# Another order of GpSimd's remainders in two stages of a two-layer adaptive FFN kernel

## The chip, the cores and the metric

The kernel runs on one core of a Trainium2 chip. The metric is the device time of one execution in microseconds, the median of several runs. The engines are named as the profile names them: PE (TensorE's matmuls; PEld is its weight load), DVE (VectorE), ACT (ScalarE), POOL (GpSimd), SP (SyncE, which issues most DMAs).

## The reference

64 samples of 32 rows by 512 columns pass two layers. In each, a small operation conditioned on a vector per sample mixes the rows, and an FFN with low-rank experts, of which each row keeps two, is added to the input:

```python
x = x + L0_ffn(L0_cond(x, cond_128, ...), gate_w, base_w, base_b, lora_A, lora_B)
x = x + L1_ffn(L1_cond(x, cond_128, conv_weight, c_weight, fside_S_0), router_w, A, B)

# L0_cond: att = softmax(mlp(cond)); agg_w = att . weight (8 kernels); out[o,h] = agg_w[o,i] x[i,h] + agg_b[o]
# L0_ffn : top-2 of 8 gates, softmax; out = x base_w' + base_b + 2 * sum_e w_e (x A_e') B_e'
# L1_cond: grouped 1-D convolution over the 512 columns, 9 taps, 4 groups of 8 rows; + context + bias
# L1_ffn : top-2 of 4 gates, softmax; out = 4 * sum_e w_e (x A_e') B_e'
```

## The kernel before

The 2048 rows are 16 tiles of 128; four tiles make a group, and there are G = 4 groups of 512 rows. All five engines run one program each, whose order is written out by hand, and they meet only through counting semaphores: an engine's instruction waits until a count is reached, and everything behind it on that engine waits too.

To keep fp32 precision, each operand of a matmul is split in a rounded part and a remainder: `xTh`/`xTl` (the input), `x1Th`/`x1Tl` (the sum after layer 0), `xsh`/`xsl` (sums of even and odd columns of it), `zh`/`zl` (layer 1's projections before the convolution). ACT makes the rounded parts (functions named `..._high`), POOL or DVE the remainders (`..._low`). A product takes three matmuls: high by high, high by low, low by high (`hi_lo`, L1099 to L1101).

The stages of the loops with index i = 1 and 2 work on three groups at once: group p = i - 1 passes its convolution and its layer 1, group i its layer 1 projection's operands, and group n = i + 1 its layer 0. PE's order in such a stage is

- `make_y(i)` (layer 0's result of group i), then `project(p, t)` for four tiles (which uses `x1Tl` and `xsl` of group p and gives the three parts S, U, V of a tile's z);
- `x_first(n, 0)`, `x_first(n, 1)` (24 matmuls on `xTh`, `xTl` of group n), `taps(p)` (27 matmuls on `zh`, `zl`, the convolution), `x_first(n, 2)`, `x_first(n, 3)`, `x_base(n, 0)`, `turn_mw(p)` (transposes the weighted rows `mw`, which the profile calls `late`), and then the rest of group n's layer 0 and `experts1(p, c)`.

`taps(p)` begins with

```python
for ready, odd, ks in ((ze_lo, False, range(QE)), (zo_lo, True, range(QE, TAPS))):
    pe.wait_ge(ready, TG * (p + 1))
```

so it waits until the even parts of all four z tiles of group p have their remainders, then for the odd parts. DVE's `z_full(p, t)` adds S to U and to V and writes one tile's even and odd part into `zf`, which has room for two tiles (it shares the memory of `outb`); it therefore waits for the remainders of tile t - 2. ACT's `z_high(p, t)` rounds them, and POOL's `z_low(p, t)` (L376 even part, 128x340; L380 odd part, 128x272) makes the remainders. ACT's `x1_high(i, t)` comes behind `z_high(p, t)`, as soon as `project(p, t)` has left `x1Th`. POOL's `x1_low(i, t)` (L387, 128x512) has to be done before `project(i, t)` in the next stage. POOL's `x_low(n, c)` (L371) gives `xTl` of chunk c, which `x_first(n, 0)` uses first. `context(g)` (L364) and `bias_rows(g)` (L359) are small products of POOL; `bias_rows(n)` shares memory with `xs` and waits for the last `xsl` of group i. DVE, behind `z_full(p, 3)`, makes the sums of group i (L920, 128x256) and their remainders (L788), eight operations with both inputs in SBUF, and then `route1(p)`, the gates of layer 1, whose last instruction is `mw` (L892); `mix_late` (L807) is a 128x512 product of DVE between the `z_full` of stage 1.

The order of POOL in stages 1 and 2 is that of the loop in the diff below; stage 3 (the `else` branch) and the first stage stand outside it. In stage 1, POOL's last two `x1_low` come behind `bias_rows(2)` and behind a wait for `mw_ok`, which `route1(0)` gives.

Of the kernel before, what the change touches and what calls it, by code (L numbers as in the profile page):

```python
# [12 lines left out]
G = 4  # L13
TG = 4
C = 32
BT = P // C
D = 512
DC = D // P
# [26 lines left out]
def two_layer_mixer(nc: bass.Bass, xT, early, wrep, lgw, wT, wrow, lbT, az, tapw, b1T, side, out):  # L45
    with ExitStack() as ctx:
# [3 lines left out]
        def sem(name):  # L50
            return ctx.enter_context(nc.semaphore(name))
# [108 lines left out]
        def x_parts(g):  # L160
            return (xTh, xTl) if g else (x1Th, x1Tl)
# [53 lines left out]
        def lg_cols(t):  # L215
# [12 lines left out]
        attb_mm, attl_ok, attT_mm, attT_ok, prod_ok, agg_ok, mix_ok, mixb_mm, mixb_ok, obc_ok, obc_hi, obc_lo = (  # L228
            sem(n) for n in ("attb_mm", "attl_ok", "attT_mm", "attT_ok", "prod_ok", "agg_ok", "mix_ok",
                             "mixb_mm", "mixb_ok", "obc_ok", "obc_hi", "obc_lo"))  # L230
# [3 lines left out]
        lgt_ok, lgsum_mm, lgsum_ok, azt_ok, wsum_ok, brow_mm, xb_ok, ctx_mm, ctx_ok, pjsum_mm, pjsum_ok, pj_ctx_ok = (  # L234
            sem(n) for n in ("lgt_ok", "lgsum_mm", "lgsum_ok", "azt_ok", "wsum_ok", "brow_mm", "xb_ok", "ctx_mm", "ctx_ok",
                             "pjsum_mm", "pjsum_ok", "pj_ctx_ok"))
# [13 lines left out]
        pj_mm, pj_ok, gate1_step, dif1_ok, ex1_ok, mw_ok, mwT_mm, mwT_hi, mwT_lo, d_mm, out_ok = (  # L250
            sem(n) for n in ("pj_mm", "pj_ok", "gate1_step", "dif1_ok", "ex1_ok", "mw_ok",
                             "mwT_mm", "mwT_hi", "mwT_lo", "d_mm", "out_ok"))
# [21 lines left out]
        def x1_part(i, n):  # L274
            hi, lo = x1_parts(i)
            if i < G - 1:
                return x1T[:, i % 2, :, cols(n)], hi[:, :, cols(n)], lo[:, :, cols(n)]
            return x1T[:, i % 2, n, :], hi[:, n, :], lo[:, n, :]
# [59 lines left out]
        def _(pool):  # L338
# [14 lines left out]
            def bias_rows(g):  # L353
                if g == 1:
                    pool.wait_ge(obc_lo, 1)
                elif g:
                    pool.wait_ge(xs_lo, TG * g)
                b0 = g * TG * BT
                nc.gpsimd.tensor_tensor(obc, attT[:, b0:b0 + TG * BT].unsqueeze(2).to_broadcast([K0, TG * BT, C]),  # L359
                                        early_s[0:K0, A_MB:A_MB + C].unsqueeze(1).to_broadcast([K0, TG * BT, C]),  # L360
                                        ALU.mult).then_inc(obc_ok, 1)

            def context(g):
                nc.gpsimd.tensor_tensor(pj_ctx[:, :, :], pj_sum[:, :].unsqueeze(1).to_broadcast([P, TG, PJ]),  # L364
                                        ctxbias[:, TG * g:TG * (g + 1)].unsqueeze(2).to_broadcast([P, TG, PJ]),
                                        ALU.mult).then_inc(pj_ctx_ok, 1)

            def x_low(g, c):
                pool.wait_ge(x_hi, DC * g + c + 1)
                hi, lo = x_parts(g)  # L370
                nc.gpsimd.tensor_tensor(lo[:, c, :], xT_s[:, g % 2, c, :], hi[:, c, :].bitcast(F32),  # L371
                                        ALU.subtract).then_inc(x_lo, 1)

            def z_low(p, t):
                pool.wait_ge(ze_hi, TG * p + t + 1)
                nc.gpsimd.tensor_tensor(zl[:, t, 0:QE, :].rearrange("p k e -> p (k e)"), zf[:, t % 2, 0:NE],  # L376
                                        zh[:, t, 0:QE, :].bitcast(F32).rearrange("p k e -> p (k e)"),
                                        ALU.subtract).then_inc(ze_lo, 1)
                pool.wait_ge(zo_hi, TG * p + t + 1)
                nc.gpsimd.tensor_tensor(zl[:, t, QE:TAPS, :].rearrange("p k e -> p (k e)"), zf[:, t % 2, NE:NE + NO],  # L380
                                        zh[:, t, QE:TAPS, :].bitcast(F32).rearrange("p k e -> p (k e)"),
                                        ALU.subtract).then_inc(zo_lo, 1)

            def x1_low(i, n):
                pool.wait_ge(x1_hi, TG * i + n + 1)
                full, hi, lo = x1_part(i, n)
                nc.gpsimd.tensor_tensor(lo, full, hi.bitcast(F32), ALU.subtract).then_inc(x1_lo, 1)  # L387
# [65 lines left out]
                sums_low(t)  # L453
            for i in range(1, G):
                p, n = i - 1, i + 1
                if i == 1:
                    x_low(n, 0)
                    x_low(n, 1)
                    z_low(p, 0)
                    x_low(n, 2)  # L460
                    z_low(p, 1)
                    x_low(n, 3)
                    z_low(p, 2)
                    z_low(p, 3)
                    pool.wait_ge(ctx_ok, 1)
                    pool.wait_ge(pjsum_ok, 1)
                    pool.wait_ge(mix_ok, BT * (G - 1))
                    context(0)
                    x1_low(i, 0)
                    x1_low(i, 1)  # L470
                    bias_rows(n)

                    pool.wait_ge(mw_ok, 1)
                    x1_low(i, 2)
                    x1_low(i, 3)
                elif n < G:
                    for c in range(DC):
                        x_low(n, c)
                    z_low(p, 0)
                    x1_low(i, 0)  # L480
                    z_low(p, 1)
                    x1_low(i, 1)
                    z_low(p, 2)
                    z_low(p, 3)
                    x1_low(i, 2)
                    x1_low(i, 3)
                    bias_rows(n)
                else:
                    for c in range(DC):
                        x1_low(i, c)  # L490
                    for t in range(TG):
                        z_low(p, t)
                if i < G - 1:
                    pool.wait_ge(pj_ok, i)
                    context(i)
# [1018 lines left out]
```

## Time and profile before

| | |
|---|---|
| median of 3 runs | 176.58 us (176.37 to 177.42) |
| profiled execution | 177.42 us |
| its span, first to last instruction | 175.7 us |
| PE busy | 169.9 us, 97% |
| DVE, ACT, POOL busy | 125.4, 87.1, 94.2 us |

The profiled execution is one of the three runs, the longest. Its time is 1.7 us more than its span; all the rows below are in microseconds from the start of that span. Shares are of the span. Matmuls overlap in the pipeline, so the step from one start to the next says how long one takes, not the duration in its row.

### The profile page before, as it was taken

The page shows a single profiled execution, that of the slowest core. Times are in us where ns is not written, and L with a number is a line of the kernel's source. Part 1 is how long each engine was busy: PE and PEld are TensorE (multiplying, and loading weights), DVE is VectorE, ACT ScalarE, POOL GpSimd, SP SyncE. Part 2 cuts the span into 40 slices and gives each one's busy share as a digit, 9 for nine tenths or more (in the row PEclk, how much of TensorE's full clock was granted, in tenths as well). Part 3 has the DMA queues.
Part 4 walks back from the last instruction along what each step waited for, and adds up shares of the span by engine and source line. Part 5 has one row for each costly group of instructions (what it writes and reads, how often), then busy time and mean ns, then how long its engine had stood idle before and what let it go on. Part 6 is the DMA issues. An engine that isn't in the chain of part 4 may idle for free.

```text
span 175.7 us, 3106 instructions
## 1 busy us (share of the span) xinstructions
PE 169.9 (97%) x1098; PEld 159.1 (91%) x1098; DVE 125.4 (71%) x259; ACT 87.1 (50%) x204; POOL 94.2 (54%) x98
## 2 busy tenths in 40 slices
PE   7999999999999999999999999999999999999990
PEld 7878889999899999998899999999899999999880
DVE  6479199689963559998997336998997954367660
ACT  3864659886453477624251367332315463235231
POOL 8420507999199899936119199730006695066000
PEclk9999999999999999999999999999999999999999
DMA  5999500524001500000032000000041000000336
GB/s 176 237 332 393 202 0 0 194 69 164 14 0 60 168 16 0 4 0 0 0 134 111 0 0 0 4 2 0 15 167 60 0 0 4 2 0 0 122 121 239
DMA packets 7215, 13.21 MB, mean 75 GB/s; under 512 B 800, under 2 KB 1696, under 8 KB 7200
## 3 DMA queue, kind: packets, MB, share of 16 engines
q1 hardware_dynamic: 6768, 12.62, 21.1%
q10 hardware_dynamic: 432, 0.39, 0.7%
q8 instruction: 9, 0.15, 0.4%
q14 instruction: 6, 0.05, 0.1%
HBM read 8.82 MB, written 4.19 MB: 74 GB/s over the span
## 4 chain that ended last, share of the span: by engine, by line
PE 90%; DVE 4%; ACT 2%; issue 1%; POOL 0%; ACTq 0%; DVEq 0%; POOLq 0%
PE ps L1099 21%; PE ps L1101 20%; PE ps L1100 20%; PE ps L1191 8%; PE ps L1092 3%; PE ps L1112 3%; PE ps L1129 2%; PE ps L1288 2%; PE ps L1289 2%; DVE xsl L788 1%; PE ps L1172 1%; PE ps L1300 1%; DVE xs L920 1%; PE ps L1203 1%; PE ps L1330 1%
## 5 line engine op out<-in xcount | busy, mean ns | idle before, releaser
L1099 PE MATMUL ps<-xw_h,xTh 128*128 128x264 f32 (+1 forms) x96 | 30.6, 318 | 0.0
L1100 PE MATMUL ps<-xw_l,xTh 128*128 128x264 f32 (+1 forms) x96 | 29.9, 311 | 0.0
L1101 PE MATMUL ps<-xw_h,xTl 128*128 128x264 f32 (+1 forms) x96 | 29.8, 311 | 0.0
L371 POOL TENSOR_TENSOR xTl<-xT_s,xTh 128x512 fp32r<-128x512 f32 x12 | 15.7, 1333 | 21.1 <-ACT xTh L513 15.7
L376 POOL TENSOR_TENSOR zl<-outb,zh 128x340 fp32r<-128x340 f32 x15 | 15.1, 1007 | 14.9 <-ACT zh L548 7.9
L868 DVE TENSOR_TENSOR outb<-ps,s_sb 128x340 f32<-128x340 f32 x16 | 8.2, 510 | 14.5 <-PE ps L1101 10.8
L1099 PEld LDWEIGHTS ps<-xw_h,xTh 128*128 128x128 f32 x96 | 18.1, 188 | 0.3 <-issue 0.2
L1100 PEld LDWEIGHTS ps<-xw_l,xTh 128*128 128x128 f32 x96 | 18.1, 188 | 0.1
L1101 PEld LDWEIGHTS ps<-xw_h,xTl 128*128 128x128 f32 x96 | 18.1, 188 | 0.0
L1191 PEld LDWEIGHTS ps<-mixT,xp 128*128 128x128 f32 x128 | 16.7, 191 | 1.4 <-DVE x1T L855 0.2
L387 POOL TENSOR_TENSOR x1Tl<-x1T,x1Th 128x512 fp32r<-128x512 f32 x12 | 16.5, 1388 | 2.3 <-DVE late L892 2.3
L855 DVE SCALAR_TENSOR_TENSOR x1T<-ps,side_s,xT_s 128x512 f32<-128x512 f32 x16 | 12.0, 749 | 7.4 <-PE ps L1101 7.2
L1191 PE MATMUL ps<-mixT,xp 128*128 128x128 f32 x128 | 17.1, 276 | 0.0
L548 ACT ACTIVATE zh<-outb 128x340 fp32r<-128x340 f32 x16 | 7.8, 489 | 17.1 <-DVE outb L868 12.4
L387 POOL TENSOR_TENSOR xTl<-x1T,xTh 128x512 fp32r<-128x512 f32 x4 | 6.0, 1502 | 16.6 <-ACT xTh L571 16.5
L849 DVE SCALAR_TENSOR_TENSOR xT_s<-ps,sum_w,xT_s 128x512 f32<-128x512 f32 x16 | 11.6, 742 | 1.5 <-PE ps L1203 1.5
L380 POOL TENSOR_TENSOR zl<-outb,zh 128x272 fp32r<-128x272 f32 x15 | 12.0, 798 | 0.0
L536 ACT ACTIVATE xp<-ps 128x384 f32<-128x384 f32 x12 | 5.8, 490 | 9.7 <-PE ps L1101 9.6
L556 ACT ACTIVATE ex<-dif 128x32 f32<-128x32 f32 (+1 forms) x8 | 1.8, 222 | 17.5 <-DVE dif L771 17.5
L542 ACT ACTIVATE s_sb<-ps 128x340 f32<-128x340 f32 x16 | 7.1, 443 | 6.6 <-PE ps L1101 6.4
L576 ACT ACTIVATE xsh<-xs 128x256 fp32r<-128x256 f32 x12 | 5.0, 417 | 10.0 <-DVE xs L920 5.7
L871 DVE TENSOR_TENSOR outb<-ps,s_sb 128x272 f32<-128x272 f32 x16 | 7.0, 440 | 2.1 <-PE ps L1101 1.9
(232 smaller groups left out, 519.2 us busy)
## 6 DMA issues: line engine op xcount, KB each, us to landing
xT_s<-in_xT_dram SPq DMA_DIRECT2D x16, 256.0 KB, 4.5
out_dram<-outb SPq DMA_DIRECT2D x12, 256.0 KB, 2.3
x1T<-in_wT_dram SPq DMA_DIRECT2D x4, 256.0 KB, 6.8
outb<-in_wrow_dram SPq DMA_DIRECT2D x4, 256.0 KB, 8.1
x1T<-in_az_dram SPq DMA_DIRECT2D x1, 680.0 KB, 9.4
outb<-in_tapw_dram SPq DMA_DIRECT2D x1, 576.0 KB, 3.8
out_dram<-x1T SPq DMA_DIRECT2D x2, 256.0 KB, 2.4
lgw_s<-in_lgw_dram SPq DMA_DIRECT2D x1, 272.0 KB, 3.4
```

Of the source, the lines that this page charges most:

```text
L371: nc.gpsimd.tensor_tensor(lo[:, c, :], xT_s[:, g % 2, c, :], hi[:, c, :].bitcast(F32), ALU.subtract).then_inc(x_lo, 1)
L376: nc.gpsimd.tensor_tensor(zl[:, t, 0:QE, :].rearrange("p k e -> p (k e)"), zf[:, t % 2, 0:NE], zh[:, t, 0:QE, :].bitcast(F32).rearrange("p ...
L380: nc.gpsimd.tensor_tensor(zl[:, t, QE:TAPS, :].rearrange("p k e -> p (k e)"), zf[:, t % 2, NE:NE + NO], zh[:, t, QE:TAPS, :].bitcast(F32). ...
L387: nc.gpsimd.tensor_tensor(lo, full, hi.bitcast(F32), ALU.subtract).then_inc(x1_lo, 1)
L548: nc.scalar.activation(zh[:, t, 0:QE, :].rearrange("p k e -> p (k e)"), zf[:, t % 2, 0:NE], ACT.Copy).then_inc(ze_hi, 1)
L849: nc.vector.scalar_tensor_tensor(out=xT_s[:, i % 2, c, :], in0=ps[:, BROW[i], :], scalar=sum_w[:, c:c + 1], in1=xT_s[:, i % 2, c, :], op0= ...
L855: nc.vector.scalar_tensor_tensor(out=x1T[:, i % 2, c, :], in0=ps[:, Y[c], :], scalar=side_s[:, S_BB + c:S_BB + c + 1], in1=xT_s[:, i % 2, ...
L868: nc.vector.tensor_tensor(zf[:, t % 2, 0:NE], ps[:, ring(t, "U"), 0:NE], s_sb[:, t % 2, :], ALU.add).then_inc(ze_ok, 1)
L1099: nc.tensor.matmul(dst, sh, mh, start=start and c == 0, stop=False)
L1100: nc.tensor.matmul(dst, sh, ml, start=False, stop=False)
L1101: last = nc.tensor.matmul(dst, sl, mh, start=False, stop=stop and c == n - 1)
L1191: nc.tensor.matmul(ps[:, Y[c], cols(t)], p0[:, t, cols(c)], mixer(i, t), start=t == 0, stop=False)
```

## The change

The two branches for i = 1 and for i = 2 become one. In both stages POOL now has: `x_low(n, 0..1)`, `z_low(p, 0)`, `x_low(n, 2..3)`, then for each tile t `z_low(p, t)` (from t = 1) followed by `x1_low(i, t)`. In stage 1 `context(0)` with its three waits stands between `z_low(0, 2)` and `x1_low(1, 2)`, the wait for `mw_ok` is gone, and `bias_rows(2)` comes last.

```diff
             for i in range(1, G):
                 p, n = i - 1, i + 1
-                if i == 1:
+                if n < G:
                     x_low(n, 0)
                     x_low(n, 1)
                     z_low(p, 0)
                     x_low(n, 2)
-                    z_low(p, 1)
                     x_low(n, 3)
-                    z_low(p, 2)
-                    z_low(p, 3)
-                    pool.wait_ge(ctx_ok, 1)
-                    pool.wait_ge(pjsum_ok, 1)
-                    pool.wait_ge(mix_ok, BT * (G - 1))
-                    context(0)
-                    x1_low(i, 0)
-                    x1_low(i, 1)
-                    bias_rows(n)
-
-                    pool.wait_ge(mw_ok, 1)
-                    x1_low(i, 2)
-                    x1_low(i, 3)
-                elif n < G:
-                    for c in range(DC):
-                        x_low(n, c)
-                    z_low(p, 0)
-                    x1_low(i, 0)
-                    z_low(p, 1)
-                    x1_low(i, 1)
-                    z_low(p, 2)
-                    z_low(p, 3)
-                    x1_low(i, 2)
-                    x1_low(i, 3)
+                    for t in range(TG):
+                        if t:
+                            z_low(p, t)
+                        if i == 1 and t == 2:
+                            pool.wait_ge(ctx_ok, 1)
+                            pool.wait_ge(pjsum_ok, 1)
+                            pool.wait_ge(mix_ok, BT * (G - 1))
+                            context(0)
+                        x1_low(i, t)
                     bias_rows(n)
                 else:
```

No other engine's instructions change, nor what POOL computes.

POOL's rows of stage 1 before, from `x_low(2, 2)` on (L371 is `x_low`, L376 and L380 the two halves of `z_low`, L364 `context`, L387 `x1_low`, L359 `bias_rows`):

```order
L371 TENSOR_TENSOR xTl<-xT_s,xTh 128x512
L376 TENSOR_TENSOR zl<-outb,zh 128x340
L380 TENSOR_TENSOR zl<-outb,zh 128x272
L371 TENSOR_TENSOR xTl<-xT_s,xTh 128x512
L376 TENSOR_TENSOR zl<-outb,zh 128x340
L380 TENSOR_TENSOR zl<-outb,zh 128x272
L376 TENSOR_TENSOR zl<-outb,zh 128x340
L380 TENSOR_TENSOR zl<-outb,zh 128x272
L364 TENSOR_TENSOR late<-pj_sum,ctxbias 128x272
L387 TENSOR_TENSOR x1Tl<-x1T,x1Th 128x4x128 x2
L359 TENSOR_TENSOR xs<-attT,early_s 8x512
L387 TENSOR_TENSOR x1Tl<-x1T,x1Th 128x4x128 x2
```

POOL's rows from the same place in the changed kernel:

```order
L371 TENSOR_TENSOR xTl<-xT_s,xTh 128x512 x2
L387 TENSOR_TENSOR x1Tl<-x1T,x1Th 128x4x128
L376 TENSOR_TENSOR zl<-outb,zh 128x340
L380 TENSOR_TENSOR zl<-outb,zh 128x272
L387 TENSOR_TENSOR x1Tl<-x1T,x1Th 128x4x128
L376 TENSOR_TENSOR zl<-outb,zh 128x340
L380 TENSOR_TENSOR zl<-outb,zh 128x272
L364 TENSOR_TENSOR late<-pj_sum,ctxbias 128x272
L387 TENSOR_TENSOR x1Tl<-x1T,x1Th 128x4x128
L376 TENSOR_TENSOR zl<-outb,zh 128x340
L380 TENSOR_TENSOR zl<-outb,zh 128x272
L387 TENSOR_TENSOR x1Tl<-x1T,x1Th 128x4x128
```

Three `x1_low` and `context(0)` now stand ahead of the fourth `z_low` of the group (the last L376 of each piece).

The same engine in stage 2, before, from the four `x_low(3, c)` to the end of the fourth `z_low`:

```order
L371 TENSOR_TENSOR xTl<-xT_s,xTh 128x512 x4
L376 TENSOR_TENSOR zl<-outb,zh 128x340
L380 TENSOR_TENSOR zl<-outb,zh 128x272
L387 TENSOR_TENSOR x1Tl<-x1T,x1Th 128x4x128
L376 TENSOR_TENSOR zl<-outb,zh 128x340
L380 TENSOR_TENSOR zl<-outb,zh 128x272
L387 TENSOR_TENSOR x1Tl<-x1T,x1Th 128x4x128
L376 TENSOR_TENSOR zl<-outb,zh 128x340
L380 TENSOR_TENSOR zl<-outb,zh 128x272
L376 TENSOR_TENSOR zl<-outb,zh 128x340
L380 TENSOR_TENSOR zl<-outb,zh 128x272
```

And in the changed kernel, down to the second `z_low`; from there on the rows are those of the changed stage 1 without `context`:

```order
L371 TENSOR_TENSOR xTl<-xT_s,xTh 128x512 x2
L376 TENSOR_TENSOR zl<-outb,zh 128x340
L380 TENSOR_TENSOR zl<-outb,zh 128x272
L371 TENSOR_TENSOR xTl<-xT_s,xTh 128x512 x2
L387 TENSOR_TENSOR x1Tl<-x1T,x1Th 128x4x128
L376 TENSOR_TENSOR zl<-outb,zh 128x340
L380 TENSOR_TENSOR zl<-outb,zh 128x272
```

Two `x_low` went behind the first `z_low`, and a third `x1_low` ahead of the fourth.

## Rows read from the trace of the kernel before

**Rows 1.** The page: span, PE's busy time, granted clock in 40 slices.

```profile
span 175.7 us, 3106 instructions
...
PE 169.9 (97%) x1098; PEld 159.1 (91%) x1098; DVE 125.4 (71%) x259; ACT 87.1 (50%) x204; POOL 94.2 (54%) x98
...
PEclk9999999999999999999999999999999999999999
```

**Rows 2.** Waits of PE after its first matmul: total us, times, longest us.

```profile
PE ps L1264 <- DVE late L892: 0.2, 1, 0.2
```

**Rows 3.** POOL's timeline, stage 1: start us, us, engine line op count [idle before].

```profile
63.65 1.29 POOL L371 TENSOR_TENSOR xTl<-xT_s,xTh 128x512 fp32r<-128x512 f32 x1
...
67.77 1.37 POOL L376 TENSOR_TENSOR zl<-outb,zh 128x340 fp32r<-128x340 f32 x1
69.09 0.77 POOL L380 TENSOR_TENSOR zl<-outb,zh 128x272 fp32r<-128x272 f32 x1
69.83 0.92 POOL L376 TENSOR_TENSOR zl<-outb,zh 128x340 fp32r<-128x340 f32 x1
70.70 0.96 POOL L380 TENSOR_TENSOR zl<-outb,zh 128x272 fp32r<-128x272 f32 x1
71.62 0.82 POOL L364 TENSOR_TENSOR late<-pj_sum,ctxbias 128x272 f32<-128x272 f32 x1
...
80.41 3.03 POOL L387 TENSOR_TENSOR x1Tl<-x1T,x1Th 128x512 fp32r<-128x512 f32 x2 [2.27 <-DVE late L892]
```

**Rows 4.** PE's timeline, stage 1: first and last of 27 tap matmuls, before `turn_mw(0)`.

```profile
71.65 0.29 PE L1099 MATMUL ps<-zh,tap_h 128*128 128x272 f32 x1
...
74.92 0.29 PE L1101 MATMUL ps<-zh,tap_l 128*128 128x272 f32 x1
...
79.88 0.34 PE L1101 MATMUL ps<-xw_h,xTl 128*128 128x384 f32 x1
80.38 0.44 PE L1264 MATMUL ps<-ident,late 128*128 128x128 f32 x2 [0.16 <-DVE late L892]
```

**Rows 5.** DVE's timeline, stage 1: `mix_late`, `z_full(0, 3)`, sums, `route1(0)`.

```profile
66.70 1.66 DVE L807 TENSOR_TENSOR above<-att_last,wrep_s 128x512 f32<-128x512 f32 x1
68.28 0.50 DVE L868 TENSOR_TENSOR outb<-ps,s_sb 128x340 f32<-128x340 f32 x1
...
70.01 1.93 DVE L920 TENSOR_TENSOR xs<-x1T 128x256 f32<-128x256 f32 x2
...
75.68 0.43 DVE L920 TENSOR_TENSOR xs<-x1T 128x256 f32<-128x256 f32 x1
...
76.93 0.43 DVE L879 TENSOR_TENSOR late<-ps,late 128x272 f32<-128x272 f32 x1
```

**Rows 6.** POOL's timeline, stage 2.

```profile
91.61 5.02 POOL L371 TENSOR_TENSOR xTl<-xT_s,xTh 128x512 fp32r<-128x512 f32 x4 [7.57 <-ACT xTh L513]
100.39 0.92 POOL L376 TENSOR_TENSOR zl<-outb,zh 128x340 fp32r<-128x340 f32 x1 [3.76 <-ACT zh L548]
...
103.25 0.93 POOL L376 TENSOR_TENSOR zl<-outb,zh 128x340 fp32r<-128x340 f32 x1
104.13 0.77 POOL L380 TENSOR_TENSOR zl<-outb,zh 128x272 fp32r<-128x272 f32 x1
104.86 1.30 POOL L387 TENSOR_TENSOR x1Tl<-x1T,x1Th 128x512 fp32r<-128x512 f32 x1
106.11 0.93 POOL L376 TENSOR_TENSOR zl<-outb,zh 128x340 fp32r<-128x340 f32 x1
...
115.91 0.63 POOL L364 TENSOR_TENSOR late<-pj_sum,ctxbias 128x272 f32<-128x272 f32 x1
```

**Rows 7.** PE's timeline, stage 2: last of `x_first`, first tap matmul, `turn_mw(1)`.

```profile
110.37 0.28 PE L1101 MATMUL ps<-xw_h,xTl 128*128 128x264 f32 x1
110.49 0.29 PE L1099 MATMUL ps<-zh,tap_h 128*128 128x272 f32 x1
...
118.90 0.38 PE L1264 MATMUL ps<-ident,late 128*128 128x128 f32 x2
```

## The prediction

> **What bounds the kernel now.** I read the page's first two parts first. TensorE (PE) is busy 169.9 of 175.7 us, VectorE (DVE) 71%, GpSimd (POOL) 54%, and the granted clock is full in every slice [rows 1]. So the program is as long as PE's list of matmuls, and anything that makes PE wait adds to it one for one. The list of PE's waits then shows how little it waits today: between its first and last matmul only 0.2 us, for the weighted rows `late` that DVE makes in `route1` [rows 2]. The remaining idle time of PE lies before its first matmul and after its last.
>
> The change touches POOL's order alone. POOL has idle time, so its total doesn't matter. What matters is when single results of it are ready. Three things ask for POOL's results here: PE's `project` for `x1Tl`, PE's `taps(p)` for all four `zl` tiles of the group before; DVE's `z_full(p, t)` for `zl` of tile t-2, since the buffer `zf` has two places. `taps(p)` waits for `ze_lo` at 4(p+1), which is counted up by the even half of the fourth `z_low`. I therefore take the order of POOL's rows and ask when that fourth even half ends.
>
> **Stage i=1 today.** The fourth even half starts at 69.83 and ends at 70.75, the odd half at 71.66 [rows 3]. PE starts `taps(0)` at 71.65 without idling, 0.9 us after the even half, and works on it until 75.05 (27 matmuls, 3.4 us) [rows 4]. The cover is thus 0.9 us. The two `x1_low(1, 2..3)` stand behind the wait for `mw_ok` and run from 80.41 [rows 3]. Their user, `project(1, t)`, stands behind `turn_mw(0)`, the rest of `x_base` and `make_y(2)` in PE's order, so nobody waits for them today, and nobody gains if they come earlier.
>
> **Stage i=1 after.** Up to 63.65, where `x_low(2, 2)` starts, POOL's order is the same. Between that moment and the end of the fourth even half there now stand: two `x_low`, `x1_low(1,0)`, `z_low` 1, `x1_low(1,1)`, `z_low` 2, `context(0)`, `x1_low(1,2)`, and the even half itself. So three `x1_low` and `context(0)` have been put ahead of it. I price by POOL's step from start to start where nothing disturbs it: an `x_low` 1.255 us (5.02 for four), a z half 0.88 (103.25 to 104.13) and 0.73 (104.13 to 104.86), an `x1_low` 1.25 (104.86 to 106.11) [rows 6]. `context` takes 0.63, the duration of its undisturbed run at 115.91 [rows 6]. The sum is 2.51 + 1.25 + 1.61 + 1.25 + 1.61 + 0.63 + 1.25 + 0.92 = 11.0 us, where the last term is the even half's own duration, so the even half ends at 74.7 if nothing disturbs POOL. That is the lower end: a PE wait of 74.7 - 71.65 = 3.0 us.
>
> POOL is disturbed, though. Where DVE runs an operation with both inputs in SBUF, POOL's step gets longer: the even half of 67.77 takes 1.32 to the next start at 69.09 instead of 0.88, just when the 512-wide product of L807 (begun 66.70, 1.66 us) is at work [rows 3, 5]; this stands in the new order too, +0.44. The 256-wide sums and remainders of DVE that begin at 70.01 are smaller: the odd half at 70.70 has a step of 0.92 instead of 0.73, +0.19 [rows 3, 5]. In the new order four of these eight DVE operations (two `sums`, one `sums_low`, a third `sums`) fall ahead of the end of the fourth even half: +0.72 at 0.18 each. That puts the end at 74.7 + 0.44 + 0.72 = 75.85, and the PE wait at **4.2 us**. I take this value because those rows are the same operations in the same place. The upper end: if five of them fell ahead of it and each held POOL for the whole 0.43 us that such a sum takes undisturbed (75.68, POOL idle) [rows 5], 74.7 + 0.44 + 2.15 = 77.3, a wait of 5.6 us. As to a rule: the Trainium skill, page "SBUF — State Buffer", section "Who interferes with whom", says that a DVE instruction with two SBUF inputs and a GpSimd instruction that reads SBUF hold the shared port in turn, for the whole instruction. By that rule the four DVE operations would cost their full length and the wait would be 4 x (0.43 - 0.18) = 1.0 us longer than I take; the trace agrees in direction, its 0.19 is smaller.
>
> The other clients in this stage. `z_full(0, 3)` on DVE needs `z_low` 1, which now ends at about 69.5 (63.65 + 2.51 + 1.25 + 1.61 + 0.44) instead of before 67.77; it stood at 68.28 [rows 5], so DVE shifts by 1.2 us, and with it the sums behind it. ACT's `z_high(0, 3)` and `mix_place(3)` shift alike. That costs nothing: `route1(0)` began at 76.93 [rows 5], and it now cannot begin before PE's taps end, 75.9 + 3.4 = 79.3. DVE's last sum is due at about 79.0. `bias_rows(2)` and `context(1)` follow POOL's last `x1_low`, at about 78.2 and behind DVE's last remainder; the first's user, ACT's `bias_high`, stands behind the exponential inside `route1(0)` anyway. From 79.3, `route1` has 3.4 us of work (76.93 to PE's start at 80.38), while PE has `x_first(2, 2..3)` and `x_base(2, 0)` ahead of `turn_mw(0)`, 75.05 to 80.06, 5.0 us. So the small wait of today, 80.38 less 80.06 (the last start 79.88 and its 0.18 step), **0.3 us, goes away** [rows 4]. What is late next on PE is nothing that I can find: every later signal is made by engines that PE releases, so they all move with it.
>
> **Stage i=2 after.** The order changed here too: `z_low(1, 0)` stands ahead of `x_low(3, 2..3)`, and three `x1_low(2, t)` instead of two stand ahead of the fourth z tile. Today all four `x_low` run from 91.61 for 5.02 us and then POOL idles 3.76 us until `zh` comes at 100.39 [rows 6]. Two of the `x_low` leave that idle time and go behind 100.39, where POOL has no room: that is the real loss here. From 100.39: 1.61 + 2.51 + 1.25 + 1.61 + 1.25 + 1.61 + 1.25 + 0.92 = 12.0, the fourth even half ends at 112.4, against PE's start of `taps(1)` at 110.49 [rows 7]: 1.9 us at least. With the same four DVE sums at 0.18, 113.1, a wait of **2.6 us**; the upper end, five at 0.43, is 4.1. `x_low(3, 3)` is ready at 104.5, and its user `x_first(3, 0)` starts 24 matmuls of 0.12 us ahead of the taps, at 107.6 [rows 7], so that user waits for nothing. `turn_mw(1)` had no wait here (118.90, no idle) [rows 7], so nothing is given back. Stage i=3 and the end of the program keep their order.
>
> **The sum.** 4.2 + 2.6 - 0.3 = +6.5 us. The profiled execution has a span of 175.7 and a time of 177.4, so it would be 182.2 and 183.9; put on the median of the runs, 176.6 + 6.5 = **183.1 us**. With the lower ends, 3.0 + 1.9 - 0.3 = +4.6, 181.2. With the upper ends, 5.6 + 4.1 - 0.3 = +9.4, 186.0.
>
> **Rivals.** (1) *The clock falls.* PE would stand still for some 4 us in one piece. No row of this trace shows such a pause after the first matmul, and none shows a clock below full. If the grant dropped to the lower of its levels (1.2 of 2.4 GHz) in the first pause and stayed there for the length of one taps block, 3.4 us of work would take 6.8: 183.1 + 3.4 = 186.5. For it speaks the length of the pause; against it, that the pause is short and matmuls are dense around it. The Trainium skill, page "TensorE: Matmul & The Clock Gate", section "HAM oscillation — how this bites in real kernels", has pauses of this kind end in a cold PE; the time by it would be that of this rival. (2) *Only one pause.* If `x_low(3, 2)` and `x_low(3, 3)` found room before `zh` comes, or POOL did its part of stage 2 faster than the rows have it by 1.9 us and more, that stage would be free: 176.6 + 4.2 - 0.3 = 180.5. It would need POOL to save 1.9 of 12.0 us with no idle in it; I see no row for it. The same time would come if two of the three `x1_low` that went ahead cost nothing. (3) *Faster.* What the change relieves is the stretch 80.41 to 83.40, where two `x1_low` stand beside DVE's route work. If the fourth even half still came before 71.65, PE would lose its 0.3 us wait and DVE would pass its route undisturbed, worth at most 0.44 us by the disturbance found above for one operation: 176.6 - 0.7 = 175.9. It decides from the point where the 11.0 us of POOL's work fit into 8.0; that is ruled out unless the steps of POOL are far from serial. (4) *No change.* If PE could go on with later matmuls while `taps` waits, the pause would be filled: 176.6. PE's instructions follow in order behind their waits, so I give it little.
>
> **How the numbers follow.** My forecast, two pauses of the size above, 0.72; rival 1, 0.17; rival 2, 0.06; rival 3, 0.02; rival 4, 0.03. The range runs from the lower ends, 181.0, to rival 1, 186.5. About 1% is what a measurement of this kernel can tell from no change. Faster by over that 0.02, within it 0.03, slower 0.95.
>
> **What the changed profile would show.** In PE's waits two new entries for the first matmul of `taps` (L1083 to L1085 in the new numbering), about 4.2 and 2.6 us long, released by POOL's `zl` of L376; between them no new wait, and none for `late`. In POOL's timeline the fourth even half ends near 75.9, and in stage 2 near 2.6 us after PE is ready. PE's busy time stays 170 us, or is longer by a few us if rival 1 is true, with a slice of PEclk under 9. I am wrong in size if the DVE operations hold POOL much more or less than 0.18 us each, and wrong in kind if PE fills its pause.

## The result, and the profile after

The changed kernel takes 185.8 us (median of six, five of them between 184.8 and 186.0, one 190.0), the kernel before 176.4 in the same comparison: a ratio of 1.051, interval 1.047 to 1.055. Runs over 1.5% above the fastest of their kernel are left out of all ratios and intervals here, and where too few stay no ratio is given. It is slower by 9.4 us. The forecast was 183.1; 185.8 lies in the range, near the time of rival 1. The profiled execution has a span of 183.2 us. The page of after, its part 1, the granted clock by slices, and the chain by engine, against [rows 1]:

```profile
span 183.2 us, 3105 instructions
...
PE 170.4 (93%) x1098; PEld 159.7 (87%) x1098; DVE 123.8 (68%) x259; ACT 87.1 (48%) x204; POOL 94.9 (52%) x98
...
PEclk9999999999999999699999999879999999999999
...
PE 78%; POOL 15%; ACT 2%; DVE 2%; issue 1%; ACTq 0%; DVEq 0%; POOLq 0%
```

POOL's work is as long as before, 94.9 against 94.2 us. It is now 15% of the chain that ended last, and two places have a clock below full. The waits of PE in after, against [rows 2]:

```profile
PE ps L1083 <- POOL zl L376: 6.7, 2, 4.1
```

and where they lie: PE's timeline of after, in stage 1 and in stage 2, with the matmul just ahead of each pause ([rows 4, 7]):

```profile
69.37 0.28 PE L1085 MATMUL ps<-xw_h,xTl 128*128 128x264 f32 x1
73.77 0.56 PE L1083 MATMUL ps<-zh,tap_h 128*128 128x272 f32 x1 [4.12 <-POOL zl L376]
...
83.61 0.38 PE L1248 MATMUL ps<-ident,late 128*128 128x128 f32 x2
```

```profile
113.53 0.28 PE L1085 MATMUL ps<-xw_h,xTl 128*128 128x264 f32 x1
116.39 0.37 PE L1083 MATMUL ps<-zh,tap_h 128*128 128x272 f32 x1 [2.58 <-POOL zl L376]
```

PE was ready for the taps 0.12 us (one step) after the last `x_first` matmul, at 69.49 and 113.65. From start to start the pauses are 4.28 and 2.74 us, forecast as 4.2 and 2.6. The wait for `late` is gone. POOL's timeline of after shows the order that makes the first pause ([rows 3]):

```profile
67.32 1.29 POOL L387 TENSOR_TENSOR x1Tl<-x1T,x1Th 128x512 fp32r<-128x512 f32 x1
68.58 0.92 POOL L376 TENSOR_TENSOR zl<-outb,zh 128x340 fp32r<-128x340 f32 x1
69.46 0.94 POOL L380 TENSOR_TENSOR zl<-outb,zh 128x272 fp32r<-128x272 f32 x1
70.36 0.82 POOL L364 TENSOR_TENSOR late<-pj_sum,ctxbias 128x272 f32<-128x272 f32 x1
71.14 1.44 POOL L387 TENSOR_TENSOR x1Tl<-x1T,x1Th 128x512 fp32r<-128x512 f32 x1
72.54 1.08 POOL L376 TENSOR_TENSOR zl<-outb,zh 128x340 fp32r<-128x340 f32 x1
```

The last row is the fourth even half. It ends at 73.62, 4.13 us after PE was ready, and PE starts 0.15 us later. PE had stood since 69.49, while POOL worked on rows for which nobody waited.

What the forecast's likeliest case lacked stands in the next rows. Each gives a stretch of time, its length, the busy us (and the number of instructions) of PE, PEld, DVE, ACT and POOL, then the granted clock (1.00 is 2.4 GHz, 0.50 is 1.2 GHz), and last what the DMAs did:

```profile
73.80:76.60 2.80, 2.80 (x12) 2.80 (x13) 2.66 (x4) 0.42 (x1) 2.15 (x2) 0.50 0.00 0
77.00:113.50 36.50, 36.50 (x249) 35.06 (x248) 23.52 (x54) 14.67 (x34) 13.82 (x14) 1.00 0.08 30
116.40:117.70 1.30, 1.30 (x10) 1.30 (x11) 1.20 (x3) 0.23 (x1) 1.30 (x2) 1.00 0.05 13
118.10:121.00 2.90, 2.90 (x15) 2.90 (x14) 1.09 (x2) 0.00 (x0) 1.51 (x2) 0.50 0.00 0
```

After the first pause the taps start at the lower clock. After the second they start at the full one, and the clock falls 1.3 us later. In these stretches one tap matmul takes 0.226 us, elsewhere 0.125. The two traces, from landmark to landmark of PE:

| stretch of PE | before | after | difference |
|---|---|---|---|
| start to ready for `taps(0)` | 71.65 | 69.49 | -2.16 |
| pause | 0 | 4.28 | +4.28 |
| `taps(0)` to `turn_mw(0)` | 8.73 | 9.84 | +1.11 |
| to ready for `taps(1)` | 30.11 | 30.04 | -0.07 |
| pause | 0 | 2.74 | +2.74 |
| `taps(1)` to `turn_mw(1)` | 8.41 | 10.02 | +1.61 |
| to the end of the span | 56.80 | 56.79 | -0.01 |

The sum is +7.5, the difference of the spans. Without the first row it is +9.7, which is near the +9.4 of the medians. The clock's part is 1.11 + 0.3 (the wait for `late` that went away) = 1.4 us in stage 1 and 1.6 us in stage 2. Where the -2.16 comes from, the last experiments show.

### The profile page after: what moved, and what is told of

It reads as the page before. It is cut to its first block, busy times and chain, and to the rows that moved or that the text cites. A ratio compares the mean times of both kernels' runs of the same rounds, so it can differ in the third digit from the quotient of the medians.

```text
span 183.2 us, 3105 instructions
## 1 busy us (share of the span) xinstructions
PE 170.4 (93%) x1098; PEld 159.7 (87%) x1098; DVE 123.8 (68%) x259; ACT 87.1 (48%) x204; POOL 94.9 (52%) x98
## 4 chain that ended last, share of the span: by engine, by line
PE 78%; POOL 15%; ACT 2%; DVE 2%; issue 1%; ACTq 0%; DVEq 0%; POOLq 0%
PE ps L1083 18%; PE ps L1085 18%; PE ps L1084 18%; PE ps L1175 8%; POOL zl L376 5%; POOL x1Tl L387 4%; POOL xTl L371 3%; POOL zl L380 3%; PE ps L1113 2%; PE ps L1076 2%; PE ps L1096 2%; PE ps L1272 2%; PE ps L1273 2%; PE ps L1156 1%; PE ps L1284 1%; PE ps L1187 1%
## 5 line engine op out<-in xcount | busy, mean ns | idle before, releaser
L371 POOL TENSOR_TENSOR xTl<-xT_s,xTh 128x512 fp32r<-128x512 f32 x12 | 15.8, 1337 | 26.5 <-ACT xTh L497 14.8
L376 POOL TENSOR_TENSOR zl<-outb,zh 128x340 fp32r<-128x340 f32 x15 | 15.4, 1028 | 16.9 <-ACT zh L532 10.0
L387 POOL TENSOR_TENSOR x1Tl<-x1T,x1Th 128x512 fp32r<-128x512 f32 x12 | 16.2, 1346 | 0.0
L1083 PE MATMUL ps<-zh,tap_h 128*128 128x272 f32 x27 | 9.4, 347 | 6.7 <-POOL zl L376 6.7
L387 POOL TENSOR_TENSOR xTl<-x1T,xTh 128x512 fp32r<-128x512 f32 x4 | 6.0, 1501 | 17.8 <-ACT xTh L555 17.8
L1083 PEld LDWEIGHTS ps<-zh,tap_h 128*128 128x128 f32 x27 | 6.5, 240 | 7.1 <-issue 7.1
L380 POOL TENSOR_TENSOR zl<-outb,zh 128x272 fp32r<-128x272 f32 x15 | 12.3, 817 | 0.0
```

The costliest lines, as they stand in the source:

```text
L1083: nc.tensor.matmul(dst, sh, mh, start=start and c == 0, stop=False)
```

## The experiments

Each kernel is the kernel before or the changed one with the edit shown, which is abridged in some (`s1_only`, `s2_only`, `quiet`, `dense_head`). The kernels of one comparison share their runs of the kernel before.

**One stage at a time.** The new order in stage 1 alone:

```diff
 if i == 1:        # the changed kernel's order
 elif n < G:       # stage 2 as in the kernel before
```

> The new order in stage 1 alone, stage 2 as before. Theory (each pause of PE ahead of the taps costs its own length, and the clock's fall that follows it costs more on top): pause 4.3 us, +1.4 for some 3 us of matmuls at the lower clock, -0.3 for the wait on `late` that goes away: +5.4 us over the kernel before, one stretch under full clock in the trace. Rival (the falls of the clock are chance and not caused by the pauses): +4.0 us on the median.

Measured: 184.3 us (180.8 to 184.7, four runs) against 176.1. The profiled execution is the fastest of them, 180.8. In it the pause is 4.1 us, the way from the taps to `turn_mw(0)` 9.89 us, and stage 2 has its old length: 5.4 us more than the kernel before, once both are taken with the same head. The pause and its clock loss are as expected, but the median is 3.5 us longer than this profile. A second profile of the same kernel:

> The kernel with the new order in stage 1 alone once more, for one more profile: its first profiled execution took 180.8 us, its timed ones 184.1 to 184.7. Theory (how long the matmuls behind the pause run at the lower clock differs from execution to execution): pause 4.3 us as before, a stretch at the lower clock that may be twice as long as the 3 us of the first profile, +1.4 us, and a head at either clock, 2.2 us apart. Rival (the pause itself is longer in the slow executions): a pause of 6 us or more.

Measured: 183.7 us, span 182.0. PE's timeline and the clock of the stretch behind the pause:

```profile
75.96 0.56 PE L1095 MATMUL ps<-zh,tap_h 128*128 128x272 f32 x1 [4.11 <-POOL zl L376]
...
80.63 0.43 PE L1097 MATMUL ps<-zh,tap_l 128*128 128x272 f32 x1
...
81.42 0.29 PE L1096 MATMUL ps<-zl,tap_h 128*128 128x272 f32 x1
```

```profile
76.00:81.20 5.20, 5.20 (x24) 5.20 (x25) 2.65 (x4) 0.42 (x1) 3.18 (x3) 0.52 0.01 3
```

The pause is the same to 0.01 us. The matmuls behind it stay at the lower clock until 80.9, for 4.9 us instead of 3.1, and the way to `turn_mw(0)` is 10.71 instead of 8.73; with the 0.3 us wait for `late` that is gone, the clock costs 2.3 us here. The head, the stretch up to `taps(0)`, was 2.1 us longer as well. So one and the same order gives 180.8 and 183.7, by what the clock does. The other three runs, 184.1 to 184.7, have a mean granted clock of 0.976 and 0.977, like this profile (0.976) and unlike the first (0.990). They lie 0.4 to 1.0 us above this profile, and what makes that remainder no profile shows.

The new order in stage 2 alone:

```diff
 if i == 1:        # stage 1 as in the kernel before
 elif n < G:       # the changed kernel's order
```

> The new order in stage 2 alone. Theory: pause 2.7 us, +1.6 us for one stretch at the lower clock that begins after PE has resumed: +4.3 us. Rival 1 (clock falls are chance): +2.7 us. Rival 2 (this second fall came only because of the first one, in a program already disturbed): +2.7 us and a full clock after the head.

Measured: 180.6 us (178.2 to 181.0), ratio 1.020, interval 1.009 to 1.031. PE's timeline behind the pause:

```profile
111.89 0.57 PE L1098 MATMUL ps<-zh,tap_h 128*128 128x272 f32 x1 [2.59 <-POOL zl L376]
112.71 0.43 PE L1098 MATMUL ps<-zh,tap_h 128*128 128x272 f32 x1
```

The clock fell again, this time within the pause, with nothing disturbed ahead of it. Rival 2 of this run is out. The times alone, +4.5 us with an interval of some 1.6 to 5.5, don't tell the theory's +4.3 from rival 1's +2.7; the trace does. Its pause is 2.74 us from start to start, and from the taps to `turn_mw(1)` it is 9.99 us instead of 8.41. One of the four runs, 178.2, would fit a pause without a fall.

**The pause without its idleness.** The edit in the changed kernel, in `taps(p)` ahead of its wait for `ze_lo`:

```diff
                 pe.wait_ge(xb_ok, DC * (p + 2))
+                if p < G - 2:
+                    keep_busy(PJB, (33, 20)[p])
```

> The changed kernel, with 33 matmuls of 256 columns of ones ahead of taps(0) and 20 ahead of taps(1), in the bank that the taps overwrite, so that PE isn't idle in its pauses; nothing else waits for them. Theory: POOL's order still holds the taps back, but the clock stays full: 3 us less than the changed kernel, 182.8 us. Rival (clock falls are chance): as the changed kernel, 185.8 us, with stretches under full clock. A third way: the filling is too long by some 0.1 us per stage and costs that.

Measured: 182.5 us (182.1 to 183.4), ratio 1.036, interval 1.029 to 1.043, against 1.051 for the changed kernel. PE's timeline, and the clock of four stretches:

```profile
69.49 4.11 PE L1076 MATMUL ps<-ones_r 128*128 128x256 f32 x33
73.74 0.40 PE L1083 MATMUL ps<-zh,tap_h 128*128 128x272 f32 x1
```

```profile
69.50:73.70 4.20, 4.09 (x35) 3.89 (x33) 3.75 (x5) 2.69 (x9) 4.20 (x5) 1.00 0.02 4
73.70:78.00 4.30, 4.26 (x34) 4.27 (x35) 3.35 (x6) 0.42 (x1) 3.39 (x4) 1.00 0.00 0
112.40:115.00 2.60, 2.45 (x21) 2.24 (x19) 2.50 (x3) 0.85 (x3) 2.60 (x4) 1.00 0.00 0
115.00:119.00 4.00, 4.00 (x31) 4.00 (x32) 3.09 (x5) 0.42 (x1) 3.30 (x3) 1.00 0.00 0
```

The taps start at 73.74, as in after (73.77), and run at the full clock: to `turn_mw` it is 8.52 and 8.53 us instead of 9.84 and 10.02. The other runs agree: the mean granted clock of each is 0.995 to 1.000 here, and 0.962 to 0.986 in all eight executions of the changed kernel. These 53 useless matmuls make the kernel some 3 us faster: with PE idle in the pauses the clock falls, with PE busy in them it doesn't. The same filling in the kernel with stage 1 alone:

```diff
+                if p == 0:
+                    keep_busy(PJB, 33)
```

> The new order in stage 1 alone, with 33 matmuls of ones filled in ahead of taps(0). Theory: the pause costs its 4.0 us net and the clock nothing: 180.1 us on a kernel before of 176.1, and timed runs that lie close together; against 184.3 for the same order unfilled. Rival (the spread of the unfilled kernel has another cause than the clock): 184 us.

Measured: 179.7 us (179.1 to 180.4), ratio 1.022, interval 1.017 to 1.027, on 175.5. So +4.2 us, and the spread is small. Taken with the same head, the traces give +3.9 us here, against +5.4 and +6.2 in the two profiles of the unfilled order. Four of the five unfilled executions took 183.7 us or more, and none of these four did. That fits the theory for the long ones too, but on few runs; the last 0.4 to 1.0 us stay unexplained.

**What the change relieves.** The kernel before, with only the wait for `mw_ok` taken out and `bias_rows(2)` moved behind:

```diff
                     context(0)
-                    x1_low(i, 0)
-                    x1_low(i, 1)
-                    bias_rows(n)
-
-                    pool.wait_ge(mw_ok, 1)
-                    x1_low(i, 2)
-                    x1_low(i, 3)
+                    for t in range(TG):
+                        x1_low(i, t)
+                    bias_rows(n)
```

> The kernel before, in stage 1 without the wait for mw_ok and with bias_rows(2) behind the four x1_low: what the change relieves, without what it delays. Theory: nobody waited for those two x1_low, so the time is the same within 0.3 us; their move next to DVE's eight sums may make DVE's route1 late and the wait of PE for `late` grow from 0.3 to about 1 us. Rival (the beside-work of POOL and DVE in 80.4 to 83.4 cost PE something): 0.3 to 0.7 us faster.

Measured: 179.6 us (177.5 to 180.1, six runs) on 176.1, ratio 1.022, interval 1.014 to 1.029. Both were wrong: it is slower, and by more than my 1 us. DVE's, POOL's and PE's timelines:

```profile
73.50 1.33 DVE L916 TENSOR_TENSOR xs<-x1T 128x256 f32<-128x256 f32 x1
74.75 1.85 DVE L784 TENSOR_TENSOR xsl<-xs,xsh 128x256 fp32r<-128x256 f32 x2
76.53 0.43 DVE L875 TENSOR_TENSOR late<-ps,late 128x272 f32<-128x272 f32 x1
...
77.74 0.67 DVE L766 TENSOR_TENSOR above<-late 128x64 f32<-128x64 f32 x1
```

```profile
70.22 5.76 POOL L387 TENSOR_TENSOR x1Tl<-x1T,x1Th 128x512 fp32r<-128x512 f32 x4
```

```profile
80.42 0.44 PE L1260 MATMUL ps<-ident,late 128*128 128x128 f32 x2 [2.38 <-DVE late L888]
```

PE's tap matmuls began at 69.47, so DVE's `route1` (76.53) starts 7.06 us after them; before it was 76.93 - 71.65 = 5.28 [rows 4, 5]. A sum that takes 0.43 us alone takes 1.33 beside an `x1_low`. The wait for `mw_ok` held two of the four `x1_low` back from just this place. The Trainium skill, page "SBUF — State Buffer", section "Who interferes with whom", has a DVE operation with two SBUF inputs and a reading GpSimd operation block each other for a whole instruction, in the order in which they start. For DVE the rows agree (1.33 for 0.43). For POOL they show only 0.18 us per operation. The start of `route1` is thus 1.8 us later, and `route1` is 0.4 us longer: its operation at 77.74 takes 0.67 us instead of 0.21, while POOL runs `context(1)`, which came behind `route1` before. From the taps to `turn_mw(0)` it is 10.95 us instead of 8.73. These 2.2 us are part of the median's 3.5. A fall of the clock isn't the rest: the mean granted clock is 0.997 to 0.999 in five of the six runs and 0.986 in one, where a single fall left 0.990 in `s1_only`. The rest may be the length of the head (see below); that isn't shown. In the changed kernel the same crowding is there and costs nothing, since PE's taps are later still.

**The parts of stage 2.** Only the two `x_low` moved, and only the third `x1_low` moved:

```diff
-                    for c in range(DC):
-                        x_low(n, c)
+                    x_low(n, 0)
+                    x_low(n, 1)
                     z_low(p, 0)
+                    x_low(n, 2)
+                    x_low(n, 3)
```

> Stage 1 as before; in stage 2 only x_low(3, 2) and x_low(3, 3) go behind z_low(1, 0), the x1_low stay where they were. Theory: of the 2.6 us pause the third x1_low was 1.45 us (its step with DVE's sums beside it), so 1.2 us of pause stay, too short to bring the clock down: +1.2 us, 177.3. Rival (any pause here brings the clock down): +2.8 us.

Measured: 177.8 us (176.9 to 179.4) on 175.5, ratio 1.013, interval 1.005 to 1.020; a pause of 1.2 us in PE's waits, 1.3 from start to start, and 8.49 us from the taps to `turn_mw(1)` against 8.41. The clock stayed up in the profile. So the trace gives +1.4 us; the medians differ by 2.3.

```diff
                     z_low(p, 2)
+                    x1_low(i, 2)
                     z_low(p, 3)
-                    x1_low(i, 2)
                     x1_low(i, 3)
```

> Stage 1 as before, in stage 2 all four x_low ahead of z_low(1, 0) as before, and only the third x1_low(2, 2) ahead of z_low(1, 3). Theory: the fourth even half ends 1.4 us later than before, at the moment when PE asks for it: a pause of 0.1 us at most, time unchanged within 0.3 us. Rival (pauses add by instruction, so this x1_low costs its own 1.4 us here too): +1.4 us.

Measured: 176.7 us on 176.6, ratio 0.997, interval 0.990 to 1.004. No pause at the taps. The fourth even half ends at 109.95, 0.6 us later than before and not the 1.4 I expected; PE asks at 110.53. POOL had idled 0.43 us ahead of it before, and now its steps have their undisturbed length, although a sum of DVE stands beside them. POOL's rows, and DVE's:

```profile
107.78 1.30 POOL L387 TENSOR_TENSOR x1Tl<-x1T,x1Th 128x512 fp32r<-128x512 f32 x1
109.03 0.92 POOL L376 TENSOR_TENSOR zl<-outb,zh 128x340 fp32r<-128x340 f32 x1
109.92 0.77 POOL L380 TENSOR_TENSOR zl<-outb,zh 128x272 fp32r<-128x272 f32 x1
110.64 1.29 POOL L387 TENSOR_TENSOR x1Tl<-x1T,x1Th 128x512 fp32r<-128x512 f32 x1
```

```profile
108.18 4.04 DVE L920 TENSOR_TENSOR xs<-x1T 128x256 f32<-128x256 f32 x1
```

The sum takes 4.04 us instead of 0.43 and ends 0.3 us after POOL's last `x1_low`: here DVE bears the whole disturbance and POOL none. Why they share it in this way, and not as in the kernel before, isn't shown. PE pays 0.3 us for it, as `late` comes later: from the taps to `turn_mw(1)` it is 8.72 us instead of 8.41. So the two parts of the pause don't add: 1.3 + 0 is less than 2.7, as the first 1.2 us of a delay are covered.

**PE's side.** In the changed kernel, the taps behind all four `x_first`:

```diff
                 x_first(n, 1)
-                taps(p)
                 x_first(n, 2)
                 x_first(n, 3)
+                taps(p)
```

> The changed kernel with PE's x_first(n, 2) and x_first(n, 3) (24 matmuls, 2.9 us) moved ahead of taps(p) in stages 1 and 2, so that PE works in its pause. Theory: the pauses shrink to 4.3 - 2.9 = 1.4 us and to 0, the clock stays full, but PE now has only x_base(n, 0), 2.1 us, between the taps and turn_mw(p), against 3.4 us of route1: new waits for `late` of 1.3 to 1.5 us in both stages. Together about +4.2 us over the kernel before, 179.7 us. Rival (the gates shorten nothing, PE only waits elsewhere as long as before): as the changed kernel without its clock loss, 182.5 us.

Measured: 181.0 us (179.4 to 182.2) on 176.6; the profiled one has a span of 178.2 and a full clock. PE's waits:

```profile
PE ps L1248 <- DVE late L876: 2.6, 2, 1.3
PE ps L1083 <- POOL zl L376: 1.3, 1, 1.3
```

One tap pause of 1.3 us in stage 1, none in stage 2, and 1.3 us for `late` in both. The trace gives the expected +4.2 us (2.7 in stage 1, 1.5 in stage 2), the medians +4.5, from four runs that spread over 2.8 us. The mean granted clock is 0.994 or more in each of the four: pauses of 1.3 us didn't bring the clock down.

**The opposite order.** All four `x1_low` wait in both stages until both gates of DVE are done; the `x_low` and the z tiles stand as in the kernel before:

```diff
+                    bias_rows(n)
+                    pool.wait_ge(pj_ok, i)
+                    context(i)
+                    pool.wait_ge(lw_ok, n + 1)
+                    for t in range(TG):
+                        x1_low(i, t)
```

> The opposite order: in stages 1 and 2 all four x1_low wait until DVE has finished route1 and route0, so that no POOL operation stands beside DVE's two-input sums and gates; the z_low come as early as before. Theory: route1 starts when PE's taps are done, PE's wait of 0.3 us for `late` in stage 1 goes away, nothing else changes: 0.3 us faster, not to be told from the kernel before by its time, but visible in PE's waits. Rival: x_low(3, c), now behind the x1_low, come too late and hold z_low or x_first: slower by 1 us and more.

Measured: 175.35 us on 175.5, ratio 0.998, interval 0.995 to 1.001: no difference that can be told. In the trace PE no longer waits for `late`; from the taps to `turn_mw(0)` it is 8.41 instead of 8.73 us.

**The head.** The kernel before, profiled once more:

> The kernel before once more, for a second profile of it. Theory (the first 12 us of every execution run at one of several lengths of the lower clock, which the granted clock's record doesn't show before its first change): the position of the first taps is 71.7 as in the first profile or up to 2.2 us earlier, and from there on all distances are the same to 0.1 us. Rival (the 2.2 us come from DMAs that land earlier): the distances of the head differ in waits, not in the step of the matmuls.

Measured: 175.2 us, span 173.4. Early `x_base` matmuls (128x512) of the two profiles, first of this one, then of the profile that stands ahead of the prediction:

```profile
10.00 0.40 PE L1101 MATMUL ps<-xw_h,x1Tl 128*128 128x512 f32 x1
10.24 0.39 PE L1099 MATMUL ps<-xw_h,x1Th 128*128 128x512 f32 x1
```

```profile
11.03 0.63 PE L1099 MATMUL ps<-xw_h,x1Th 128*128 128x512 f32 x1
11.46 0.63 PE L1100 MATMUL ps<-xw_l,x1Th 128*128 128x512 f32 x1
...
13.19 0.39 PE L1099 MATMUL ps<-xw_h,x1Th 128*128 128x512 f32 x1
```

The step is 0.24 us in the one and 0.43 in the other, until 12.7. The taps start at 69.39 and 71.65, and from there the distances are the same (8.75 and 8.73 to `turn_mw(0)`, 56.7 and 56.8 from `turn_mw(1)` to the end). So the -2.16 of the table above is the head's clock, in the kernel before as in the changed one. Both pages give a granted clock of 1.00 there. A last run filled the head of the kernel with the opposite order:

```diff
-            keep_busy(4, 2)
+            keep_busy(4, 5)
```

(three places, and one of 3 to 5)

> The kernel of the quiet order with more filling matmuls in the first 11 us (5 instead of 2 or 3 in each of four places). Theory: the executions differ by up to 2.2 us in how long the head stays at the lower clock; with the gaps between the small matmuls filled, all heads leave it early, so the median comes down to the fast end, 175.0, unless the 11 extra matmuls cost their own 0.11 to 0.22 us each where nothing hides them. Rival (the length at the lower clock is not set by those gaps): the same spread and 1 to 2 us more.

Measured: 175.38 us on 175.31 of the kernel before (unfilled, the opposite order took 175.35 on 175.5), ratio 1.000, interval 0.997 to 1.004. Two of eleven runs still took 177.0 and 177.3. The filling costs nothing that can be told and doesn't remove the spread, so neither the theory nor the rival is right.

## Why the prediction was right or wrong

**What bounds the kernel**: right in that PE's waits add one for one, as the table shows. Wrong in one reading: "the granted clock is full in every slice". The rows at 11.03 with a step of 0.43 us were in that trace; the head ran at half speed, and I took the row of nines for the clock. With it I would have had a row at the lower level to price rival 1 with.

**Stage 1**: the fourth even half was forecast 4.2 us after PE's demand and came 4.13 after it, and the pause is 4.28 from start to start. The disturbance by DVE's sums was forecast as 0.72 us and measured as 0.63 (0.68 in stage 2): four POOL operations were each 0.15 to 0.18 us longer, and the one beside the large product 0.45. Those sizes hold for this order. They are no fixed price, as `s2_x1low` shows. `z_full(0, 3)` shifted, and DVE was ready for `route1` ahead of the taps' end, as worked out.

**The wait for `late`**, -0.3: right. That nobody gains from the earlier `x1_low` was right; that moving them is otherwise free was not asked there, and `relief` shows that alone it costs 2.2 us of PE's time. It was hidden here by the longer pause.

**Stage 2**: 2.6 forecast, 2.74 measured.

**The sum**: +6.5 forecast; without the clock it was measured as 182.5 - 176.1 = 6.4 us in the filled kernel. So the step that failed is the choice of the clock staying up, at 0.72 against 0.17 for rival 1. The clock fell at both pauses of the profiled execution, and its price was 1.4 and 1.6 us, not 3.4 us once. That rival 1's 186.5 comes so near is in part luck: it has one fall of more than twice the size where there were two. Its time is also what the range's upper end was set by; the lower end stands there as 181.0, where the sum gives 181.2. The argument "against it, that the pause is short and matmuls are dense around it" was wrong: a pause of 4.3 us brought it down in three profiles of three, one of 2.7 us in two of two; the 2.4 us of `relief` and the 1.3 us of `s2_xlow` and `taps_late` did not in theirs. The Trainium skill, page "TensorE: Matmul & The Clock Gate", section "HAM oscillation — how this bites in real kernels", speaks of PE going cold through idle gaps between bursts; the rows agree, and it deserved more than 0.17.

**Rivals 2 to 4**: neither stage was free. PE doesn't fill a pause by itself; in `taps_late`, where its order does, part of the time comes back as another wait.

## What to carry to other kernels

When a helper engine's order is changed, price it at each result that the bound engine asks for, by the cover between ready and asked (0.9 us and 1.2 us here), and not by the helper's idle share. A pause of the bound PE costs its length, and those of 2.7 and 4.3 us here also cost a stretch at the lower clock behind them; if a pause of several microseconds can't be avoided, matmuls that fill it are worth trying. And a wait that seems needless may keep an engine out of another's way: take it out alone and look at who runs beside whom.

## What the runs showed of the hardware

The granted clock as the profile gives it is 1.00 up to its first change, also where the matmul steps show the lower level: 0.43 us for 512 columns up to 12.7 us, against 0.24 later. Steps are the safer reading.

The fall can come within a pause or 1.3 us after its end (117.7 in after, 2.7 us of pause), and with the same 4.3 us pause the matmuls behind it stay at the lower level for 3.1 us in one execution and 4.9 in the next, which is 0.8 us of time. The head adds another 2.1 to 2.3 us of difference between executions of one kernel.

Between POOL and DVE the disturbance is uneven: in `relief` a 256-wide DVE sum beside a 512-wide POOL subtraction takes 1.33 us instead of 0.43, and the POOL operation is only 0.18 longer. In `s2_x1low` one such sum took 4.04 us beside four POOL operations in a row, and POOL's steps were not lengthened at all.
